# Weight rounding moved from the setup to GpSimd during attention, with attention's banks and matmul order changed, in a hybrid layer stack on one core

## What was changed

The setup no longer rounds weights; it loads and normalises the tokens and loads attention's weights. The rounding happens in attention, one 128x1536 tile for each of the first 12 groups, in three pieces: VectorE takes the exponent bits of a piece (one bitwise operation on 128x512), and GpSimd derives a large constant from them, adds it to the weights and subtracts it again (three operations on 128x512). Loads and stores of the pieces are issued between the other transfers. In attention a step has at most one projection matmul for queries, keys and output, in two PSUM banks used in turn. Values are projected for one group at a time, with four matmuls of 128 columns in place of one of 512. Values and sums of two heads share one bank, the other half of the heads following in the swapped halves, so that scaling happens twice for each group. The probability matmul is issued one step ahead, at the end of a step. The chain of small operations behind the row shift (`shift`) moves from VectorE to GpSimd, without scalar_tensor_tensor. The tiles in hold of probabilities are six, not five.

```diff
...
-NPT = 5
+NPT = 6
...
-                    for i in range(FT):
...
-                        for m, w in enumerate((w_gate, w_up)):
...
-                            keep(i - 3)
+                        tokens(b)
...
-                    for i in range(FT):
-                        dve.wait_ge(staged[i % 2], 48 * (i // 2 + 1))
...
-                                          ALU.min, ALU.max, saturate=False).then_inc(ph["clipped"], 1)
-                        dve.wait_ge(ph["halved"], i + 1)
...
-                            join(i - 1)
-                    join(FT - 1)
+                    normalised(3)
...
-                @block.gpsimd
-                def _(pool):
...
-                        pool.tensor_tensor(ph["far"][:, i % 2, :], ph["above"][:, i % 2, :],
-                                           ph["below"][:, i % 2, :], ALU.add).then_inc(ph["far_ready"], 1)
...
+            PAIR = 2 * TT
+            LATE = GROUPS + 2
+            LAST = (TT - 1, 0, 1, 2)
+            DIFF, PROB, VSUM, PA, PB = 3, 4, 5, 6, 7
+            place |= {f"o{NO + t}": t if t < DIFF else PA for t in range(TT)}
...
-                return n < LAG or n % 2 == 0
+                return n < LAG or n % 2 == 1
...
+                V = att_tail[:, 0:2 * TT * P].rearrange("p (b t n) -> p b t n", b=2, t=TT)
+                wq8 = att_tail[:, 2 * TT * P:2 * TT * P + 3 * 512].rearrange("p (j n) -> p j n", j=3)
+                power = att_tail[:, 2 * TT * P + 3 * 512:2 * TT * P + 5 * 512].rearrange("p (j n) -> p j n", j=2)
+                rz = att_tail[:, 2 * TT * P + 5 * 512:]
+                ph["N"] = att_tail[:, 2 * TT * P:2 * TT * P + TT * DM].rearrange("p (t n) -> p t n", t=TT)
...
+                    def load_piece(i, j):
+                        if i >= FT:
+                            return
+                        if i >= 1:
+                            sp.wait_ge(ph[f"kept{j}"], 16 * i)
+                        f = slice(i * P, (i + 1) * P)
+                        if j < 2:
+                            sp.dma_start(wq8[:, j].rearrange("p (k n) -> p k n", k=KT),
+                                         (w_gate, w_up)[j].rearrange("(k p) n -> p k n", p=P)[:, :, f])\
+                                .then_inc(ph[f"w_in{j}"], 16)
+                        else:
+                            sp.dma_start(wq8[:, j], w_down[f, :]).then_inc(ph[f"w_in{j}"], 16)
+                    def store_piece(i, j):
+                        if 0 <= i < FT:
+                            sp.wait_ge(ph["rounded"], 3 * i + j + 1)
+                            sp.dma_start(ffn_q[i][:, 512 * j:512 * (j + 1)], wq8[:, j]).then_inc(ph[f"kept{j}"], 16)
+                    stack_d(0)
+                    stack_qk(0)
                     const_rows()
+                    for j in range(3):
+                        load_piece(0, j)
+                    for G in range(NG + 2):
+                        if G + 1 < NG:
+                            stack_d(G + 1)
+                        store_piece(G - 1, 2)
+                        if G % GROUPS == 0 and 1 <= G <= NG:
+                            reload(G // GROUPS - 1)
+                        if 1 <= G <= NG:
+                            shift_rows(G - 1)
+                        if G + 1 < NG:
+                            stack_qk(G + 1)
+                        store_piece(G, 0)
+                        store_piece(G, 1)
+                        if G >= 1:
+                            load_piece(G, 2)
+                        load_piece(G + 1, 0)
+                        load_piece(G + 1, 1)
                     sp.wait_ge(ph["shift_rows"], 32 * NG)
+                    for j in range(3):
+                        sp.wait_ge(ph[f"kept{j}"], 16 * FT)
...
+                    def project(G, name, k):
+                        mm = pe.matmul(at(f"{name}{G}")[:, :], att_w[:, "qk".index(name), k, features(G)],
+                                       nT(G)[:, k, :], start=(k == 0), stop=(k == KT - 1))
                         if k == KT - 1:
+                            mm.then_inc(ph["filled"], 1)
+                    def value(G, t):
+                        for k in range(KT):
+                            mm = pe.matmul(at(f"v{G}")[:, t * P:(t + 1) * P], nT(G)[:, k, t * P:(t + 1) * P],
+                                           att_w[:, 2, k, features(G)], start=(k == 0), stop=(k == KT - 1))
+                        if t == TT - 1:
+                            mm.then_inc(ph["filled"], 1)
+                    def output(u, g):
+                        b, t = divmod(u, TT)
+                        pe.wait_ge(ph["scaled"], 2 * (GROUPS * b + g + 1))
+                        mm = pe.matmul(at(f"o{u}")[:, :], OT[:, b % 2, g, t * P:(t + 1) * P],
+                                       att_w[:, 3, g, :], start=(g == 0), stop=(g == GROUPS - 1))
+                        if g == GROUPS - 1:
                             mm.then_inc(ph["filled"], 1)
...
                     def weigh(m):
                         gm, im = divmod(m, GT)
-                        b, g = divmod(gm, GROUPS)
                         pe.wait_ge(ph["prob"], m + 2)
-                        if g == 0 and im == 0:
-                            pe.wait_ge(ph["v_ready"], TT * (b + 1))
-                        if im == 0 and gm >= 1:
-                            pe.wait_ge(ph["scaled"], gm)
+                        if im == 0:
+                            pe.wait_ge(ph["v_ready"], gm + 1)
+                        if im % PAIR == 0:
+                            if m >= PAIR:
+                                pe.wait_ge(ph["scaled"], m // PAIR)
+                            else:
+                                pe.wait_ge(ph["stat_read"], 4)
                         for e in range(2):
                             h, k = pair_order(im + e)
-                            hs = slice(HD * h, HD * (h + 1))
-                            vs = slice((g * HG + h) * HD, (g * HG + h + 1) * HD)
-                            pe.matmul(bank[OUT][hs, :], V[:, b % 2, k, vs], ph["PT"][:, (m + e) % NPT, :], start=(k == 0),
-                                      stop=(k == TT - 1), tile_position=(0, HD * h))
+                            pe.matmul(bank[VSUM][HD * h:HD * (h + 1), :], V[:, gm % 2, k, HD * h:HD * (h + 1)],
+                                      ph["PT"][:, (m + e) % NPT, :], start=(k == 0), stop=(k == TT - 1),
+                                      tile_position=(0, HD * h))
                         for e in range(2):
                             h, k = pair_order(im + e)
-                            at = (HD * h + P // 2) % P
-                            last = pe.matmul(bank[SUM][at:at + HD, :], ones32[:, :], ph["PT"][:, (m + e) % NPT, :],
-                                             start=(k == 0), stop=(k == TT - 1), tile_position=(0, at))
+                            o = (HD * h + P // 2) % P
+                            last = pe.matmul(bank[VSUM][o:o + HD, :], ones32[:, :], ph["PT"][:, (m + e) % NPT, :],
+                                             start=(k == 0), stop=(k == TT - 1), tile_position=(0, o))
                         last.then_inc(ph["pv"], 2)
...
                     def projections(G, i):
+                        if 1 <= G and G + 1 < NG and i < 2:
+                            key_stats(G + 1, range(2 * i, 2 * i + 2))
+                        if i == GT - 1 and G < NG:
+                            if G + 2 < NG:
+                                pe.wait_ge(ph["k_ready"], G + 3)
+                            else:
+                                pe.wait_ge(ph["shift_l"], G)
+                            value(G, 0)
+                        if i < TT - 1 and 1 <= G <= NG:
+                            value(G - 1, i + 1)
+                        if i == TT and 1 <= G <= NG:
+                            pe.wait_ge(ph["v_ready"], G)
                             pe.wait_ge(ph["shift"], G)
                             pe.transpose(at(f"r{G - 1}")[0:GT, 0:P], ph["r"][:, :], ident[:, :])\
                                 .then_inc(ph["filled"], 1)
+                        u = G - LATE
+                        if 3 <= i < 3 + GROUPS and 0 <= u < NO:
+                            if i == 3:
+                                out_read(u - 1)
+                                if G + 1 < NG:
+                                    pe.wait_ge(ph["stat_read"], 2 * (G + 2))
+                            output(u, i - 3)
+                        if 7 <= i < 7 + KT and G + 2 < NG:
+                            if i == 7:
+                                if G >= 1:
+                                    pe.wait_ge(ph["shift_l"], G)
                                 else:
+                                    pe.wait_ge(ph["k_ready"], 1)
+                            project(G + 2, "k", i - 7)
+                        if 11 <= i < 11 + KT and G + 2 < NG:
+                            if i == 11:
+                                if u >= 0:
+                                    out_read(u)
```

(161 more changed lines are left out.)

592 lines of the change are left out of this document (222 added, 370 removed).

## The program it belongs to

```python
def ffn(x, gate_w, up_w, down_w, ...):          # one set of weights, used twice
    q = lambda w: w.astype(float8_e4m3fn).astype(float32)
    return ((silu((x @ q(gate_w)) * gate_scale) * ((x @ q(up_w)) * up_scale)) @ q(down_w)) * down_scale

def attention(x, ...):                           # 16 heads of 32, sequence 512
    q, k, v = (proj(W, b) for W, b in ((Wq, bq), (Wk, bk), (Wv, bv)))
    scores = einsum('bhqd,bhkd->bhqk', q, k) / sqrt(32)
    # entropy of the softmax, mean score, mean |difference of neighbouring scores|, norm of k,
    # and position enter, each with a gate, as corrections of the scores
    attn = softmax(scores - truth_penalty + balance + order_bonus + justice + harmony, axis=-1)
    return einsum('bhqk,bhkd->bhqd', attn, v) ... @ Wo.T + bo

x = x + attention(layernorm(x))                  # x: (4, 512, 512) float32
x = x + ffn(layernorm(x))
x = x + mixer(layernorm(x))
x = x + ffn(layernorm(x))
```

## Where the time went without the edit

| | us |
|---|---|
| median of 3 executions | 1864.77 (1857.64 to 1865.78) |
| profiled execution | 1864.57 |
| its span | 1862.8 |
| first matmul of attention starts | 111.4 |
| last reading of attention's output projection ends | 906.3 |

### One profiled run, no edit

One profiled execution on the slowest core, in us unless ns is written; L12 is line 12 of the kernel. 1 busy time (PEld: TensorE's weight loads), 2 busy tenths in 40 slices (PEclk: granted clock), 3 DMA queues, 4 the chain that ended last, 5 costly groups with the idle time before them and its releaser, 6 DMA issues. The chain is left out here.

```text
span 1862.8 us, 19421 instructions
## 1 busy us (share of the span) xinstructions
PE 1573.1 (84%) x6432; PEld 1007.1 (54%) x6432; DVE 1139.6 (61%) x2140; ACT 819.7 (44%) x1692; POOL 300.8 (16%) x219
## 2 busy tenths in 40 slices
PE   0147889989988989889799999888888885999998
PEld 0123333333333333333488888666666664788886
DVE  6946766766666677675245544566666665454443
ACT  3615666665666666666212121354444443212111
POOL 3621112110211121110001101332222222010110
PEclk9988879988899999989899999999999988999999
DMA  7674454445444544450420000100000000500000
GB/s 243 234 178 56 52 74 52 52 52 74 52 52 52 75 52 52 52 74 1 189 89 1 1 0 1 46 23 1 0 1 0 1 1 3 206 23 1 23 23 23
DMA packets 60947, 101.64 MB, mean 55 GB/s; under 512 B 5140, under 2 KB 26396, under 8 KB 60848
## 3 DMA queue, kind: packets, MB, share of 16 engines
q1 hardware_dynamic: 60848, 100.40, 26.4%
HBM read 48.59 MB, written 13.63 MB: 33 GB/s over the span
## 5 line engine op out<-in xcount | busy, mean ns | idle before, releaser
L1088 PE MATMUL bank<-ffn_nH,ffn_wf 128*128 128x512 f32 x768 | 301.9, 393 | 12.2 <-DMA ffn_wf<-ffn_q 12.2
L1088 PE MATMUL bank<-ffn_nL,ffn_wf 128*128 128x512 f32 x768 | 301.3, 392 | 0.0
L1147 ACT ACTIVATE ffn_h<-bank,col 128x512 f32<-128x512 f32 x96 | 66.3, 690 | 409.5 <-PE bank L1088 409.5
L1178 DVE SCALAR_TENSOR_TENSOR ffn_h<-bank,col,ffn_h 128x512 f32<-128x512 f32 x96 | 72.1, 751 | 273.2 <-PE bank L1088 273.2
L584 PE MATMUL bank<-att_Ds,att_Qs 96*128 96x512 f32 x256 | 169.5, 662 | 65.1 <-ACT bank L769 41.8
L944 DVE SCALAR_TENSOR_TENSOR att_E<-bank,att_nmax,att_E 128x512 f32<-128x512 f32 x256 | 190.2, 743 | 40.9 <-ACT att_E L764 40.5
L797 ACT ACTIVATE att_PT<-bank,coef 128x512 f32<-128x512 f32 x256 | 174.6, 684 | 52.3 <-PE bank L601 51.8
L764 ACT ACTIVATE att_E<-bank,att_nmax 128x512 f32<-128x512 f32 x256 | 174.8, 683 | 40.8 <-DVE att_nmax L871 40.8
L871 DVE TENSOR_REDUCE att_nmax<-bank 128x1 f32<-128x512 f32 x256 | 174.1, 680 | 29.7 <-PE bank L574 29.2
L1088 PEld LDWEIGHTS bank<-ffn_nH,ffn_wf 128*128 128x128 f32 x768 | 145.9, 190 | 43.4 <-DMA ffn_wf<-ffn_q 12.9
L1088 PEld LDWEIGHTS bank<-ffn_nL,ffn_wf 128*128 128x128 f32 x768 | 145.9, 190 | 30.5
(11 more groups left out here) (169 smaller groups left out, 2835.2 us busy)
## 6 DMA issues: line engine op xcount, KB each, us to landing
ffn_wf<-ffn_q SPq DMA_DIRECT2D x24, 768.0 KB, 12.2
att_Ks<-att_tmp SPq DMA_DIRECT2D x48, 256.0 KB, 10.2
att_Qs<-att_tmp SPq DMA_DIRECT2D x48, 256.0 KB, 5.8
att_Ds<-att_tmp SPq DMA_DIRECT2D x48, 256.0 KB, 14.6
ffn_q<-setup_q SPq DMA_DIRECT2D x12, 768.0 KB, 4.5
X<-x SPq DMA_DIRECT2D x8, 1024.0 KB, 15.9
out<-X SPq DMA_DIRECT2D x16, 256.0 KB, 2.0
setup_stage<-w_gate SPq DMA_DIRECT2D x12, 256.0 KB, 3.0
```

Source lines behind the costliest of these rows:

```text
L1088: mm = pe.matmul(bank[2 * j + i % 2][:, :], w[:, k, :], part[:, k, :], start=(k == 0 and part is ph["nH"]), stop=(k == KT - 1 and part is ...
```

## Timing with the edit

Faster: a run takes 6.8% less time than it did.

The changed kernel takes 1736.9 us (median of 4, 1733.2 to 1741.0) against 1865.3 us before; the ratio is 0.932, 95% interval 0.930 to 0.935. That is 128 us less, where 65 had been forecast. The profiled execution has a span of 1738.2 us for 1862.8.

A forecast was written before the change was run, and what follows sets the result against it. The rounding chain on three engines was taken to bound the setup, and TensorE nearly to bound attention. The sum was 1864.8 - 65 + 29 - 32 = 1797 us; predicted 1800 us, between 1765 and 1840.

The forecast's parts named there:

- The setup, forecast -65: Setup: without the rounding chain, attention starts at 46 us instead of 111.4, so 65 us go, all on the path.
- Attention is close to TensorE's limit: Attention, 795 us: TensorE is busy 180 of 200 us, at 46.4 us a group.
- the return: Attention: about half of TensorE's 4.2 us a group of waits at the difference matmul comes back, 32 us in all.
- The price of the value projection: Attention: 32 value records at 191 ns, 6.1 us, against 4.3 us; adds 1.8 us a group, 29 us over 16.
- Rounding in attention, priced at nothing beyond GpSimd's time: Attention: nine rounding operations on GpSimd, 11.4 us a group, some 23 of 46 us with other work; it should keep up.
- The strongest counter-case: Attention: GpSimd's in-order queue delivers rows and keys late, groups stall 5 us, about 1909 us; chance of slower 0.05.
- Attention as a whole, forecast -3: Attention comes out near level: 29 us added for the values, 32 us returned from TensorE's waits.

## Review

### Why the kernel became 128 us faster, and the prediction missed by 63

**The main cause, in numbers.** Attention works in 16 groups of 16 steps, counted from 0, and the first twelve now round a tile of weights each. The largest part of the gain is the new setup, out of which the rounding is taken. With it alone in the kernel before, and weights not rounded, the time fell by 73.5 us, from 1863.1 to 1789.6 us; attention's first matmul comes at 40.4 us in the changed kernel and not at 111.4. The rest, some 53 us, is the balance of two larger amounts in attention. Its new order saves 136 us: with the new setup and no rounding anywhere, the kernel took 1789.6 us with the old attention and 1653.1 with the new one. The rounding in it costs 84 us, 1736.9 against 1653.1. Of these, 77 are one wait and what follows from it: VectorE reaches its operation on the third piece of weights 5 us after the load was issued, and stands for 4.9 to 7.1 us, once in each of eleven groups. With that operation three steps later, GpSimd's rounding of the piece moved back with it, and all the work kept, the kernel took 1660.2 us.

**The setup, forecast -65, measured -71 in the trace.** The mechanism was right: the rounding chain had set the end of the setup. The start of attention had been put at 46 us from VectorE's old rows, 18.7 us for sixteen normalisations, a mean of 1.23 us. In the new setup they took 7.7 us, 0.54 us each. The old mean was no price of the instruction: twelve of the sixteen took 0.54 us there too, and four took 3.30 us, each beside a GpSimd operation of 4.5 us. With GpSimd idle in the setup these four shrank.

**"Attention is close to TensorE's limit", the step that failed.** It was read from 180 of 200 us busy, and from it came the return: half of the 4.2 us a group in which TensorE idled at the difference matmul, 2 us a group or 32 in all. Measured without rounding it is 136 us, the dearer value projection already taken off. In the two full groups without rounding, a group of 46.5 us with 4.4 idle and 42.0 busy became one of 37.0 us with 0.2 idle and 36.9 busy. So nearly all of the idle time came back, not half of it, and 5 us more came out of the busy time, which had been taken for a floor although it now holds the values in more and smaller pieces. Part of that is likely the way records count: in the trace before, the record of the difference matmul at 501.02 us lasts 0.80 us, and the weight load for the next one starts 0.40 us later; in a dense stretch a probability and a score matmul stand 0.23 us apart. Nothing parts this from the rest. Another part is the clock, granted at 1.00 in the dense groups and at 0.93 before. Of the two levels 1.00 and 0.50 a mean of 0.93 puts 14% of the time, 6.5 us of a group, at the lower one; had TensorE worked through all of it, it lost 3.3 us. That is an estimate; what lowered the clock there isn't shown.

**The price of the value projection, forecast +1.8 us a group, read as +0.7.** It had been 32 records at 191 ns of weight load each, 6.1 us, against 4.3. In the trace after, eight of them take 0.81 to 0.89 us from the start of the first to the start of what follows, 3.4 us a group, since loads in a row overlap. Before, four larger records took 1.32 to 1.42 us by the same measure at the full clock, 2.7 us for the eight of a group. So the term was some 10 us and not 29. The mean duration of a record was again taken for its spacing.

**Rounding in attention, priced at nothing beyond GpSimd's time, measured +84.** That GpSimd keeps up was right: it is busy 24.4 us of a group of 44, and 23 of 46 had been forecast, though its first rounding operation takes 1.92 us and not the 1.27 assumed. The strongest counter-case, that its in-order queue would hold the groups by 5 us each, had about the right size, by luck, and the wrong engine: it is VectorE's in-order queue that waits, for a load, and TensorE stands 4.5 us a group behind it. The prediction priced the operations of the rounding, and not the moment at which the third piece is there.

**Attention as a whole, forecast -3, measured -53.7.** From its first matmul to the last output reading it went from 794.9 to 741.2 us. The forecast was +29 for the values and -32 for the order, near nothing. What came was -136 for the order with the values in it, and +84 for the rounding, two misses of which the second hid a large part of the first.

**What shortened the groups, as far as the runs tell.** On the kernel without the load wait, two orders of before put back together cost 59.7 us: two projection matmuls in a step, and VectorE's waits for query and sums right behind the matmuls they wait for. They make 3 to 4 of the 9.5 us of a group. Singly, in the groups without rounding of the kernel with the load wait, two a step cost 3.2 us and the early waits 1.9. The waits moved back alone, in the kernel before, made it 12.9 us slower, ratio 1.007: there VectorE stands 28.5 us in five groups for the scores instead. So these waits aren't the cause by themselves; they were long since TensorE was late in its steps, for which its order and the single projection bank both remain as reasons. The place of the probability matmul made no difference (2.5 us, within the spread).

Some 77 of the 136 us stay open. The traces show where to look. These are the difference matmuls of groups 6 to 10, first in the kernel before with the new setup alone, then in the new attention with both orders put back and without the load wait:

```profile
L549 PE MATMUL bank<-att_Ds,att_Qs 96*128 96x512 f32 x80 | 52.8, 661 | 20.6 <-ACT bank L734 14.1 <-DVE att_Ab L902 6.6
L576 PE MATMUL bank<-att_Ds,att_Qs 96*128 96x512 f32 x80 | 48.5, 606 | 8.8 <-DVE att_Ab L891 8.6
```

The old attention waits 14.1 us in five groups for ScalarE's reading of the difference tile, and the new one doesn't wait for ScalarE even with the old orders. Among what was not undone is one line of the change that bears on just this: from step 24 on ScalarE reads the difference tiles of the odd steps and no longer those of the even ones (`act_differs`). The others are the single projection bank of before, the two products of pairs in one step while the scaling is awaited, the values projected 512 columns at a time, the row shift's chain on VectorE (ten small operations a group), and the tiles of probabilities in hold. None was tried alone, so the cause of this part isn't shown.

**Where the gain is hidden.** Put back in the changed kernel itself, two projection matmuls a step cost nothing, 1737.4 us, while the groups without rounding lengthened from 37.0 to 40.2 us. A group that stands still once for a load takes up other delays in that standstill. An undoing is to be measured on a kernel without the larger wait.

### What to carry to other kernels

When background work is woven into a pipelined loop, place each operation on an in-order engine of the loop by when its data lands, not by when the engine has room: a load that took 12.5 us to land cost 7 us a group here when its user stood three steps behind the issue, and nothing at six steps. Don't take an engine's busy share for how full it is where records overlap; take the spacing of records in the densest stretch, times their number, and compare that with the stretch. A trace often has a control in it, here two full groups without rounding beside twelve with it; read before any further run it gave 66 us for the rounding, where 84 were measured.

### What the runs showed of the hardware

**A conversion on VectorE beside GpSimd.** In groups 6 to 10 of the changed kernel, the conversion of the keys, 128x512 float32, falls onto a GpSimd operation of the rounding, and takes 1491 ns on the mean. In the kernel with the third piece later it doesn't, and only the GpSimd operation that waits for it follows:

```profile
L816 DVE CAST att_tmp<-att_k 128x512 fp32r<-128x512 f32 x5 | 7.5, 1491 | 0.0
```

```profile
L816 DVE CAST att_tmp<-att_k 128x512 fp32r<-128x512 f32 x5 | 2.1, 421 | 0.0
```

The first line is of the changed kernel, the second of the other. The maximum, read from PSUM, keeps its 680 to 682 ns in both kernels and before. The Trainium skill, SBUF — State Buffer, section "SBUF: two separate sides", says that VectorE and GpSimd share one pair of ports as an exclusive lock, which a VectorE operation in a two-port mode and a GpSimd operation each hold for the whole instruction. The two lines agree with it, 1491 against 421 ns, and so does the setup before, where the first of each four normalisations took 3.30 us beside a GpSimd addition and the other twelve, with GpSimd idle, 0.54 us:

```profile
36.01 4.47 POOL L365 TENSOR_TENSOR setup_far<-setup_above,setup_below 128x1536 f32<-128x1536 bf16 x1 [1.82 <-DVE setup_below L286]
37.47 3.30 DVE L156 TENSOR_SCALAR setup_N<-X,mv,ln_r 128x512 f32<-128x512 f32 x1
```

**GpSimd's operation with two constants.** Multiply and maximum on 128x512 float32 take 1.92 us in one instruction, an addition or subtraction of two tiles 1.27 to 1.32 us. On 128x16 tiles a product with a column takes 0.33 us and a sum of two tiles 0.22 us.

**The clock after a standstill.** TensorE was idle from about 434.8 to 440.0 us in the changed kernel; the clock was still 1.00 until 438 and stood at 0.50 from 439 to 445, when TensorE had long work again. In the kernel without the load wait groups 6 to 10 have a mean clock of 1.00, and 0.92 in the changed kernel. A standstill costs more than itself: these groups take 44.3 us on the mean for 37.1, 7.2 us more, and TensorE's wait at the difference matmul is 4.5 of that.
